# Graph layer with residual layernorm: lots of the last tiles, a joint root and shift, and late stores on a second queue

**Profiler page.** One profiled execution on the slowest core, in us unless ns is written; L12 is line 12 of the kernel. 1 busy time (PEld: TensorE's weight loads), 2 busy tenths in 40 slices (PEclk: granted clock), 3 DMA queues, 4 the chain that ended last, 5 costly groups with the idle time before them and its releaser, 6 DMA issues.

```text
span 661.9 us, 11726 instructions
## 1 busy us (share of the span) xinstructions
PE 555.2 (84%) x5184; PEld 420.9 (64%) x5184; DVE 602.5 (91%) x415; ACT 75.8 (11%) x205; POOL 292.3 (44%) x368
## 2 busy tenths in 40 slices
PE   4598788799788998879888888987978988899797
PEld 4588556476555665556666655755655665579797
DVE  2998999999999999999999999999999999999995
ACT  3400000001010010101001010010101001011111
POOL 7714432425433244441435423354352445337762
PEclk9898889989889988989988899897999888999899
DMA  8999999999999999999999999999999999999995
GB/s 335 423 421 420 421 421 419 421 419 421 423 420 422 423 421 421 422 423 421 422 422 422 421 423 423 421 422 421 423 420 422 422 421 421 422 422 418 411 401 182
DMA packets 42204, 273.07 MB, mean 413 GB/s; under 512 B 5824, under 2 KB 7744, under 8 KB 10816
## 3 DMA queue, kind: packets, MB, share of 16 engines
q0 software_dynamic: 38720, 268.45, 97.7%
q1 hardware_dynamic: 3072, 4.16, 1.8%
q10 hardware_dynamic: 384, 0.07, 0.1%
HBM read 270.57 MB, written 2.10 MB: 412 GB/s over the span
## 4 chain that ended last, share of the span: by engine, by line
PE 42%; DMA 39%; POOL 9%; DVE 5%; issue 4%; POOLq 0%; ACT 0%
DMA ring<-in_adj_dram,quarter 39%; PE acc L338 34%; POOL ring L501 9%; DVE ring L459 5%; PE acc L343 5%; PE acc L351 1%; PE rows_ps L358 1%; POOL quarter L494 0%; PE late_ps L364 0%; PE h_ps L364 0%; POOLq L65 0%; ACT sum_t L289 0%; DVE late_normed L455 0%; POOL ident L516 0%; DVE late_stats L449 0%
## 5 line engine op out<-in xcount | busy, mean ns | idle before, releaser
L459 DVE STREAM_TRANSPOSE ring<-ring 128x2048 f32<-128x2048 f32 (+1 forms) x270 | 588.5, 2192 | 51.6 <-DMA ring<-in_adj_dram,quarter 49.5
L338 PE MATMUL acc<-ring,h 128*64 128x256 f32 x3584 | 451.9, 403 | 88.7 <-DVE ring L459 88.7
L338 PEld LDWEIGHTS acc<-ring,h 128*64 128x64 f32 x3584 | 310.8, 145 | 202.7 <-DVE ring L459 95.1
L501 POOL DMA_INDIRECT ring<-in_adj_dram,quarter x244 | 230.9, 947 | 340.3 <-PE acc L338 274.3
L343 PE MATMUL acc<-ring,h 128*64 128x128 f32 x1024 | 61.5, 277 | 4.2 <-DVE ring L459 4.2
L343 PEld LDWEIGHTS acc<-ring,h 128*64 128x64 f32 x1024 | 58.7, 139 | 5.1 <-issue 4.7
L273 ACT ACTIVATE sum_t<-acc,bias_col 128x256 f32<-128x256 f32 x22 | 10.4, 474 | 246.2 <-PE acc L338 246.2
L562 POOL DMA_INDIRECT ring<-in_adj_dram,piece x32 | 30.5, 953 | 9.5 <-issue 9.5
L245 ACT COPY rows_sb<-rows_ps 128x128 f32<-128x128 f32 x30 | 8.0, 266 | 210.6 <-PE rows_ps L358 210.6
L351 PEld LDWEIGHTS acc<-x_t,ident 128*64 128x64 f32 x256 | 26.7, 176 | 6.9 <-issue 4.1
L351 PE MATMUL acc<-x_t,ident 128*64 (+1 forms) x256 | 27.0, 263 | 0.0
(11 more groups left out here) (36 smaller groups left out, 44.5 us busy)
## 6 DMA issues: line engine op xcount, KB each, us to landing
ring<-in_adj_dram,quarter POOLq DMA_INDIRECT x244, 17.4
ring<-in_x_dram SPq DMA_DIRECT2D x1, 2048.0 KB, 7.8
out_dram<-x_t SPq DMA_DIRECT2D x8, 128.0 KB
out_dram<-x_t SPq DMA_DIRECT2D x28, 32.0 KB
ring<-in_adj_dram,piece POOLq DMA_INDIRECT x32, 21.6
out_dram<-late_normed SPq DMA_DIRECT2D x3, 32.0 KB, 2.6
w<-in_L_gnn_W_dram ACTq DMA_DIRECT2D x2, 16.0 KB, 7.1
out_dram<-late_normed ACTq DMA_DIRECT2D x1, 32.0 KB, 1.5
```

The lines of the kernel that those rows point to most:

```text
L338: return nc.tensor.matmul(bank(2 * i)[e * F:(e + 1) * F, 0:2 * P], h[:, chunk, :], rows, start=(chunk < 2), stop=(chunk >= CHUNKS - 2))
L459: return nc.vector.transpose(at, at)
L501: pool.indirect_dma_start(ring[:, s, n % RING, :], None, adj_quarters, bass.IndirectOffsetOnAxis(ap=quarter[:, j:j + 1], axis=0),).then_in ...
```

**Starting point.**

- Time, median of 3 runs: 663.62 us (663.61 to 664.48)
- The profiled execution's own time: 663.67 us
- Its span in the trace: 661.9 us
- Busy: TensorE matmul, VectorE, GpSimd, ScalarE: 84%, 91%, 44%, 11%
- Loads of adj (q0): MB, share of 16 DMA engines: 268.45 MB, 97.7%
- Mean rate over the span: 413 GB/s
- VectorE's 270 transposes, busy: 588.5 us
- Granted TensorE clock, mean: 0.932 of full speed

**Task.**

```python
def reference(x, adj, L0_gnn_W, L0_gnn_b):
    h = x @ L0_gnn_W
    y = x + adj @ h + L0_gnn_b
    return _layernorm(y, axis=-1)      # (y - mean) / sqrt(var + 1e-5)
```

**Modification.** Tile 60 joins the tiles that are loaded, turned and multiplied in lots (two of 1024 columns), and the last tile has lots of 1024, 512 and 512 columns instead of four of 512. GpSimd's root and VectorE's shift of block 14 now take the columns of tiles 60 and 61 along, in place of separate operations for each of the two tiles, whose output ScalarE now applies after the sum of tile 62, behind block 14. Block 13's rows and tile 60 are turned to rows at the places of the lots. ScalarE's queue issues the stores of tiles 60 and 61, which SyncE's queue issued before, and the last two of the eight stores of kept blocks.

```diff
@@ -42,7 +42,7 @@
     LAST = BLOCKS - 1
 
 
-    LOTS = {TILES - 3: (1024, 1024), TILES - 2: (1024, 1024), TILES - 1: (512, 512, 512, 512)}
+    LOTS = {TILES - 4: (1024, 1024), TILES - 3: (1024, 1024), TILES - 2: (1024, 1024), TILES - 1: (1024, 512, 512)}
     END = TILES - len(LOTS)
     PAIRS = (TILES - 2 * TPB) // 2
     PAIRED = 2 * PAIRS
@@ -55,7 +55,12 @@
     KEPT = 7
     TOGETHER = 4
     TURN = 1024
+
+
     POOLED = 2
+    WIDE = TPB + POOLED
+
+    ACT_STORES = 2
     assert TPB == NQ and N == QUAD * NQ and (LAST - KEPT) % TOGETHER == 0
     assert len(BANKS) == PAIRS and VPT * 2 * 8 == SQ
     assert XP == 2 * SQ and CHUNKS == XP and 2 * QUAD >= XP * F
...
@@ -152,6 +152,8 @@
         out_tile = out.rearrange("(j b p) k -> j b p k", j=TPB, b=BLOCKS)[:, LAST]
         normed = x_t[:, :, :, :].rearrange("k v a r -> k (v a r)").rearrange("k (b w) -> k b w", b=BLOCKS)
 
+        kept = [(b, j) for b in range(KEPT, LAST, TOGETHER) for j in range(TPB)]
+
         def lots(n):
 
             at = 0
@@ -177,6 +179,10 @@
 
             return n // 2 * 2 + 2 if n < PAIRED else n + 1
 
+        def columns(b):
+
+            return WIDE if b == LAST - 1 else TPB
+
         def bank(n):
 
             return acc[BANKS[n // 2] if n < PAIRED else n % 2]
@@ -186,26 +192,20 @@
         @block.sync
         def _(sp):
             sp.dma_start(x_sb, x.rearrange("(p m) k -> p m k", m=XP)).then_inc(x_landed, 16)
-            def store(b, blocks):
-                sp.wait_ge(normed_ready, b + blocks)
+            for b in range(KEPT):
+                sp.wait_ge(normed_ready, b + 1)
                 for j in range(TPB):
-                    sp.dma_start(out_v[j][:, b:b + blocks],
-                                 normed[j:P:TPB, b:b + blocks]).then_inc(stored, 16)
-
-            for b in range(KEPT):
-                store(b, 1)
-            for t in range(POOLED):
-                sp.wait_ge(late_applied, t + 1)
-                sp.dma_start(out_tile[t], late_normed[:, t, :]).then_inc(last_stored, 16)
+                    sp.dma_start(out_v[j][:, b:b + 1], normed[j:P:TPB, b:b + 1]).then_inc(stored, 16)
 
             for s in range(SPT):
                 sp.wait_ge(lot_landed[TILES - 1, len(LOTS[TILES - 1]) - 1][s], 16)
-            for b in range(KEPT, LAST, TOGETHER):
-                store(b, TOGETHER)
+            for b, j in kept[:len(kept) - ACT_STORES]:
+                sp.wait_ge(normed_ready, b + TOGETHER)
+                sp.dma_start(out_v[j][:, b:b + TOGETHER], normed[j:P:TPB, b:b + TOGETHER]).then_inc(stored, 16)
 
             sp.wait_ge(late_normed_ready, TPB - POOLED)
             sp.dma_start(out_tile[TPB - 1], late_normed[:, TPB - 1, :]).then_inc(last_stored, 16)
-            sp.wait_ge(stored, (KEPT + (LAST - KEPT) // TOGETHER) * TPB * 16)
+            sp.wait_ge(stored, (KEPT * TPB + len(kept)) * 16)
             sp.wait_ge(last_stored, TPB * 16)
 
         @block.scalar
@@ -253,9 +253,11 @@
                 last.then_inc(normed_ready, 1)
 
             def tile_apply(t):
-                act.wait_ge(late_shift_ready, t + 1)
+
+                act.wait_ge(shift_ready, LAST)
+                i, at = (LAST - 1) % 2, TPB + t
                 nc.scalar.activation(late_normed[:, t, :], late_ps[t][:, 0:F], ACT.Identity,
-                                     bias=late_shift[:, t:t + 1], scale=late_rstd[:, t:t + 1]
+                                     bias=shift[:, i, at:at + 1], scale=rstd[:, i, at:at + 1]
                                      ).then_inc(late_applied, 1)
 
             act.wait_ge(bias_landed, 16)
@@ -297,10 +299,19 @@
                     stage(PAIRS + 1)
                 elif b == LAST and t == 1:
                     normalise(LAST - 2)
-                    tile_apply(0)
+                elif b == LAST and t == 2:
                     normalise(LAST - 1)
-                elif b == LAST and t == 2:
-                    tile_apply(1)
+                    for late in range(POOLED):
+                        tile_apply(late)
+                    for late in range(POOLED):
+                        act.wait_ge(late_applied, late + 1)
+                        act.dma_start(out_tile[late], late_normed[:, late, :]).then_inc(last_stored, 16)
+                    for s in range(SPT):
+                        act.wait_ge(lot_landed[TILES - 1, len(LOTS[TILES - 1]) - 1][s], 16)
+                    for first, j in kept[len(kept) - ACT_STORES:]:
+                        act.wait_ge(normed_ready, first + TOGETHER)
+                        act.dma_start(out_v[j][:, first:first + TOGETHER],
+                                      normed[j:P:TPB, first:first + TOGETHER]).then_inc(stored, 16)
             act.wait_ge(late_normed_ready, 1)
             act.dma_start(out_tile[POOLED], late_normed[:, POOLED, :]).then_inc(last_stored, 16)
 
@@ -399,12 +410,9 @@
                         last = multiply(n, chunk, ring[:, :, n % RING, chunk * SQ:(chunk + 1) * SQ])
                         if chunk == 1:
                             add_x(bank(n)[:, 0:P], n // NQ * VPT, n % NQ)
-                        elif chunk == CHUNKS // 4 and b == LAST and t > 0:
-                            tile_to_rows(t - 1)
-                        elif chunk == CHUNKS // 2 and t < 2:
-                            j = PAIRS - 2 + t + (HALF if b == LAST else 0)
-                            pe.wait_ge(rows_left, j)
-                            to_rows(j)
+                        elif chunk == CHUNKS // 2 and t < HALF:
+                            pe.wait_ge(rows_left, PAIRS - 2 + t)
+                            to_rows(PAIRS - 2 + t)
                 else:
                     for k, at, width, lot in lots(n):
                         pe.wait_ge(lot_turned, lot_turns[n, k])
@@ -412,11 +420,11 @@
                             last = multiply(n, at // SQ + c, lot[:, :, c * SQ:(c + 1) * SQ])
                             if k == 0 and c == 1:
                                 add_x(bank(n)[:, 0:P], n // NQ * VPT, n % NQ)
-                            elif k == 0 and c == 8:
+                            elif k == 0 and c == 8 and t > 0:
                                 tile_to_rows(t - 1)
-                            elif k == 0 and c == 24 and n == END:
-                                pe.wait_ge(rows_left, PAIRS + 1)
-                                to_rows(PAIRS + 1)
+                            elif k == 0 and c == 24 and t < HALF:
+                                pe.wait_ge(rows_left, PAIRS + t)
+                                to_rows(PAIRS + t)
                 last.then_inc(tile_done, 1)
             tile_to_rows(TPB - 1)
 
@@ -441,17 +449,19 @@
                 dve.wait_ge(rstd_ready, b + 1)
                 if b >= 2:
                     dve.wait_ge(normed_ready, b - 1)
-                nc.vector.scalar_tensor_tensor(shift[:, i, :], moments[:, :, 0], -1.0, rstd[:, i, :],
+                cols = columns(b)
+                nc.vector.scalar_tensor_tensor(shift[:, i, 0:cols], moments[:, 0:cols, 0], -1.0, rstd[:, i, 0:cols],
                                                ALU.mult, ALU.mult).then_inc(shift_ready, 1)
 
             def tile_moments(t):
                 dve.wait_ge(late_rows_ready, t + 1)
                 nc.vector.bn_stats(late_stats[:, t, :], late_ps[t][:, 0:F]).then_inc(late_stats_ready, 1)
                 dve.wait_ge(late_stats_ready, t + 1)
-                nc.vector.bn_aggr(late_moments[:, t, :], late_stats[:, t, :]).then_inc(late_moments_ready, 1)
+                at = moments[:, TPB + t, :] if t < POOLED else late_moments[:, t, :]
+                nc.vector.bn_aggr(at, late_stats[:, t, :]).then_inc(late_moments_ready, 1)
 
             def tile_apply(t):
-                dve.wait_ge(late_rstd_ready, t + 1)
+                dve.wait_ge(late_rstd_ready, t - POOLED + 1)
                 nc.vector.tensor_scalar(late_normed[:, t, :], late_ps[t][:, 0:F], late_moments[:, t, 0:1],
                                         late_rstd[:, t:t + 1], ALU.subtract, ALU.mult).then_inc(late_normed_ready, 1)
 
@@ -473,7 +483,9 @@
                         for landed in lot_landed[n, k][s:s + subs(n, k)]:
                             dve.wait_ge(landed, 16)
                         turn(lot[:, s:s + subs(n, k), :].rearrange("p s (c r) -> p s c r", r=SQ)).then_inc(lot_turned, 1)
-                    if (n, k) == (TILES - 2, 0):
+                    if (n, k) == (END, 1):
+                        row_stats(LAST - 2)
+                    elif (n, k) == (TILES - 2, 0):
                         row_shift(LAST - 2)
                     elif (n, k) == (TILES - 2, 1):
                         row_stats(LAST - 1)
@@ -481,7 +493,7 @@
                         tile_moments(1)
                     elif (n, k) == (TILES - 1, 0):
                         row_shift(LAST - 1)
-                    elif (n, k) == (TILES - 1, 2):
+                    elif (n, k) == (TILES - 1, 1):
                         tile_moments(2)
             tile_moments(3)
```

(45 more changed lines are left out.)

**Outcome.** The kernel needs nearly the same time, 0.20% more.

The changed kernel takes 664.98 us, median of 16 runs (663.78 to 665.66), the kernel before 663.48 us in 16 runs (662.62 to 664.48). The ratio is 1.0020, interval [1.0012, 1.0027]: slower by 0.2%, about 1.3 to 1.5 us. The profiled execution took 665.01 us.

What follows compares the result with a forecast made beforehand. TensorE was taken to set the time near the end: last tile from about 648.9, 7.9 us long, ending at 656.8, 0.5 us earlier, less a small part for low clock: about 0.4 us off, 663.2 us, 8 in 10 within 662.2 to 664.4.

Steps and rivals of the forecast that it cites:

- The wait ahead of tile 60 goes: At tile 60, two lots remove most of TensorE's 2.56 us idle and probably 1.0 us of low clock: 3.5 us off backlog.
- the 646.6 of the forecast: Near the end, TensorE would be through with tile 62 by about 646.6 us.
- VectorE's order of work hardly changes: Near the end, VectorE would keep its order and start on the last tile at 644.28 us, as before.
- TensorE waits some 2.3 us ahead of the last tile: Ahead of the last tile, TensorE would wait some 2.3 us for four transposes, turned at about 648.9, instead of two.
- The low clock after that wait: After the wait ahead of the last tile, a low clock might cost up to 1.0 us; only a small part was counted.
- The rival that the forecast named: Full low-clock stretch after the last tile's wait, and smaller waits at lots VectorE paces: 664.5 us; slower given 0.14.
- The last tile takes 7.9 us at the full clock: On TensorE, the last tile needs 128 matmuls at 57 ns and 0.6 us of smaller ones, 7.9 us, ending at 656.8.
- The joint root and shift and the stores on ScalarE leave the path alone: At the end, the joint root and shift and ScalarE's stores would not affect the limiting path; the tail behind it stays.
- In sum 0.4 us less: For the whole kernel, about 0.4 us less, 663.2 us; faster by over 0.2% given 0.16, within 0.2% 0.70.

**Why the prediction was wrong.**

The forecast was 663.2 us, 0.4 us faster, within 662.2 to 664.4; measured were 664.98 us against 663.48, slower by 0.2%.

**The main cause.** The change uses up TensorE's backlog at the end, so that TensorE now stands idle ahead of the last tile until VectorE has turned its first lot (the first 1024 columns), and it makes VectorE late there. In the profiled execution of the changed kernel (665.01 us, where the median is 664.98) the chain of work that ended last runs from GpSimd's root of the variance of block 12, which VectorE needs for a small operation between its transposes, through VectorE's transposes to that lot, and through TensorE from there. GpSimd now computes that root behind eight loads of tile 60, of 1.25 us each, instead of four. VectorE waited 3.92 us for it, and was still 1.36 us late at the last tile (645.64 against 644.28). TensorE, which had run through the last tile without a wait before, waited 2.30 us and started it at 650.38, where the forecast had 648.9. These 1.48 us, and 0.24 for the tile itself, are all of the 1.72 us by which TensorE ended later than forecast (658.52 against 656.8).

Putting the root back alone didn't bring the forecast gain: a wait of that length can be followed by a low clock. With the root behind four loads again VectorE was on time, but the kernel took 664.56 us (ratio 1.0017 [1.0008, 1.0026]): in its profiled execution TensorE waited 2.48 us, its clock was then granted at 0.63 and 0.52 from 649 to 653 us, near the lower of the two levels (1.2 GHz), and the last tile took 9.71 us instead of 8.14. With the root put back and 2 us of matmuls that nobody reads put into the wait, the kernel took 663.90 us and stood level with the one before (1.0005 [0.9996, 1.0013]); with those filler matmuls alone 664.66 us (1.0020 [1.0011, 1.0029]). How the loss divides between lag and clock is not settled: the filler reached beyond the wait where VectorE was late, and the changed kernel's own trace shows no low clock at the last tile (granted 1.00), so in how many of its executions there was one isn't known.

Nor does the late root cost the same in every execution. The kernel before had about 3.0 us to spare for it, against 5.0 us of added loads; the rest of the wait comes from GpSimd's restart, which follows the clock of a pair of tiles multiplied earlier (granted 0.83 from 571 to 581 us in the changed kernel's trace). In a trace with the same late root in which that clock was 1.00 and GpSimd restarted at 589.17 us instead of 591.12, VectorE waited 2.23 us and started the last tile at 644.37, as before the change.

**Point by point.**

- *The wait ahead of tile 60 goes, some 3.5 us off TensorE's backlog, and not off the end.* The wait is gone, but with the late root only 1.5 us reached the last tile: ScalarE takes tile 62's sum at 648.12 instead of 649.59, since TensorE now started tile 59 at 616.29 instead of 613.52, behind the late VectorE. With the root put back the sum was taken at 646.92, near the 646.6 of the forecast.
- *VectorE's order of work hardly changes, and it starts on the last tile at 644.28.* This step failed. The order was read from VectorE's own instructions, and not from the root that one of them waits for: the diff moves that root from behind the fourth load of tile 60 to behind the eighth. In the profile before, it ended at 600.4 for a shift at 603.39, about 3.0 us to spare, against 5.0 us of added loads. VectorE's shift came 3.8 us later than before; it made up 2.4 of these by the last tile, about half of that from the 0.16 to 0.2 us that it used to wait for a load ahead of each transpose, and 1.36 us were left.
- *TensorE waits some 2.3 us ahead of the last tile.* It measured 2.30 us, but by luck: it was through with tile 62 some 1.5 us later than forecast, and the first lot was turned 1.3 us later too.
- *The low clock after that wait counts for a small part.* Right for the changed kernel's trace, where the last tile ran at 1.00, and too little for what can happen: in the trace with the root put back it was worth 1.6 us (9.71 against 8.14 us for the last tile), and the runs of that kernel lay between 663.45 and 665.97. With the wait filled they lay between 663.68 and 664.46. The rival that the forecast named, a low clock in the last tile and a last tile paced by VectorE, for 664.5 us, was close in time; it had the low clock and not the late root.
- *The last tile takes 7.9 us at the full clock.* 8.14 in the changed kernel, 8.1 with the wait filled: 0.2 us under-sized.
- *The joint root and shift and the stores on ScalarE leave the path alone.* Right as far as the traces show: from the last matmul to the end of the span it is 4.6 us in both, and with the two other things mended no loss is left that the runs resolve.
- *In sum 0.4 us less.* It did not come even with both mended. In that execution TensorE started the last tile at 649.59 instead of 648.9 and ended at 657.74, as VectorE's last transpose of the first lot had to wait for its load, which landed at 648.18. The forecast had no term for the loads at this place.

The late root alone, put into the kernel before, cost nothing that can be measured (663.94 us, ratio 1.0005 [0.9996, 1.0014]), though VectorE waited 4.9 us for it there: TensorE was behind at the end and had no wait of its own. As far as these runs show, it takes the lost backlog to make such a lag count.

Going back to four lots of 512 in the last tile is no cure as the kernel stands: it took 665.91 us, and 666.34 us with the root of block 12 put back. Four loads more put the joint root of block 14 2.2 us later (648.36 against 646.15), VectorE waited 2.84 us for it, and in the profiled execution of the latter TensorE's wait behind it was followed by a low clock again (0.72 and 0.50). What the wide first lot costs by itself was not tried.

**What to carry to other kernels.**

A piece of small work that stands in an engine's queue behind a fixed number of DMA issues moves when a transfer is split, even if no byte more is moved: count the issues ahead of it (here 1.25 us each), and look how much time its reader had to spare, in more than one execution (the restart ahead of these issues moved between 589.2 and 592.2 us). Time won for an engine with a backlog is worth only what the next producer leaves open; look for the wait at which it will stop, and for what that wait brings with it, a low clock after it included. To test whether an idle time hurts by its length or by the clock after it, fill it with work that nobody reads, and take the duration of one such piece from a trace first.

**What the hardware showed that was not expected.**

A matmul with the same shape, 128 x 64 weights and 128 columns, took 57 ns in the tiles (6.27 us for 110) and some 110 ns in the filler (3.82 us from the first start to the 36th). The tiles' matmuls write partitions 0 to 63 and 64 to 127 of the bank in turn, the filler's all wrote 0 to 63. The Trainium skill, page "TensorE: Matmul & The Clock Gate", section "Why this matters for your kernels", says that small matmuls run at the same time when each puts its output into a column group of its own, 32 PSUM partitions wide. The outputs here are 64 wide; the two durations, a factor of 1.9 apart, would fit two such places at work in turn. That this is the reason was not tried by a run of its own; the filler also wrote the same place in PSUM each time.

A wait of 2.3 to 2.7 us ahead of TensorE was followed by a low clock in some places (0.63 and 0.52 behind 2.48 us at the last tile with the early root, 0.72 and 0.50 behind 2.31 us with four lots as well) and not in others (1.00 behind 2.30 us at the last tile of the changed kernel, 1.00 from 613 to 620 us behind its 2.73 us), in kernels that differ by the place of one operation or by one lot. With the early root the spread of the times went with it: 2.5 us with the wait, 0.8 us with most of it filled. With the late root the filler left the spread at 3.1 us; there the wait for the root differed too (2.23, 3.92 and 4.91 us in three profiled executions).
